# Experts' rows are loaded in 32-row blocks and turned by VectorE

## The edit

The rows are loaded in four DMAs for each expert: the j-th takes features 64j to 64j+63 of all 160 rows to partitions 32j to 32j+31, as five blocks of 32 rows. One transposing instruction of VectorE, which turns 32x32 blocks, writes `xdT` from it. Partition p of `xdT` then holds features 2p and 2p+1 in place of p and p+128, so w1 is loaded in that order, and the products that gather expert 0 read their rows with a stride of two. TensorE's transposes and one of the two PSUM banks for them fall away.

```diff
             def load_w1(e, i):
-                sp.dma_start(w1_sb[i][:], w1[e].rearrange("(k p) f -> p k f", p=P)).then_inc(w1_in[i], 16)
+                sp.dma_start(w1_sb[i][:], w1[e].rearrange("(p k) f -> p k f", k=KD)).then_inc(w1_in[i], 16)
...
             def load_rows(e, i):
-                sp.dma_start(q_rows[i][:], queue[bass.ts(e, CAP), 0:D].rearrange("(s p) c -> p s c", p=SR)
-                             ).then_inc(rows_in[i], 16)
+                for j in range(P // BLOCK):
+                    sp.dma_start(q_blocks[i][j * BLOCK:(j + 1) * BLOCK],
+                                 queue[bass.ts(e, CAP), j * KD * BLOCK:(j + 1) * KD * BLOCK
+                                       ].rearrange("(s r) c -> r s c", r=BLOCK)).then_inc(rows_in[i], 16)
...
-            def take_xd(e, i, first):
-                dve.wait_ge(xdT_ready, e + 1)
+            def turn_xd(turn, i, first):
+                e = NQ * turn + i
+                loads = turn + (1 if i > 0 else 0)
+                dve.wait_ge(rows_in[i], 16 * (P // BLOCK) * loads)
                 if not first:
 
                     dve.wait_ge(hidden_ready, 3 * e - 3)
-                dve.tensor_copy(xdT[i % 2][:], ps_xdT[i % 2][:, 0:KD * CAP].rearrange("p (k c) -> p k c", c=CAP)
-                                ).then_inc(xdT_taken, 1)
+                dve.transpose(xdT[i % 2][:].rearrange("p k (s r) -> p s k r", r=BLOCK),
+                              q_blocks[i][:].rearrange("p s (r k) -> p s k r", k=KD)).then_inc(xdT_taken, 1)
...
             def dispatch(n, ts):
 
+                turned = rows[n % 2][:, :, 0:D].rearrange("p t (m k) -> p t k m", k=KD)
                 for t in ts:
                     pe.wait_ge(at_slot_ready[n % 2], t + 1)
                     for k in range(KD):
-                        last = pe.matmul(ps_xdT[0][:, k * CAP:(k + 1) * CAP], rows[n % 2][:, t, k * P:(k + 1) * P],
+                        last = pe.matmul(ps_xdT[:, k * CAP:(k + 1) * CAP], turned[:, t, k],
...
-            def xdT_of(turn, i, first):
-                e = NQ * turn + i
-                pe.wait_ge(rows_in[i], 16 * turn + 16)
-                if not first:
-                    pe.wait_ge(xdT_taken, e - 1)
-                for k in range(KD):
-                    for s in range(2):
-                        last = pe.transpose(ps_xdT[i % 2][:, k * CAP + s * SR:k * CAP + (s + 1) * SR],
-                                            q_rows[i][:, s, k * P:(k + 1) * P], ident[0:SR, 0:SR])
-                last.then_inc(xdT_ready, 1)
...
                 first_product(turn, i, first)
                 second_product(turn, i, first)
-                if first:
-                    xdT_of(0, 1, True)
                 first_product(turn, i + 1, False)
-                if not (late and i == 2):
-                    ahead = (turn, 2) if i == 0 else (turn + 1, 0)
-                    for k in range(2):
-                        xdT_of(ahead[0], ahead[1] + k, False)
                 rest_product(turn, i, first)
```

More of the change, by code:

```diff
@@ L58, in flamingo_kernel @@
     REST = CAP - P
+    BLOCK = 32
     ROW = 2 * D + 2
@@ L158, in flamingo_kernel @@
         w2_sb = [sb(f"w2_{i}", [P, KF, D]) for i in range(2)]
-        q_rows = [sb(f"q_rows{i}", [SR, 2, D]) for i in range(NQ)]
+        early_rows = sb("early_rows", [SR, 2, D])
+        q_blocks = [sb(f"q_blocks{i}", [P, CAP // BLOCK, KD * BLOCK]) for i in range(NQ)]
         base = [sb(f"base{i}", [P, 2, ROW - D]) for i in range(NQ)]
@@ L174, in flamingo_kernel @@
         route_home, count_home = ps_wide, ps_wide
-        ps_hidden, ps_y, ps_xdT, ps_rest = bank[0:3], bank[3], (bank[4], bank[7]), (bank[5], bank[6])
+        ps_hidden, ps_y, ps_xdT, ps_rest = bank[0:3], bank[3], bank[4], (bank[5], bank[6])
         pool_waited, dve_waited = sem("pool_waited"), sem("dve_waited")
@@ L189, in flamingo_kernel @@
         w2_in = [sem(f"w2_in{i}") for i in range(2)]
+        early_in = sem("early_in")
         rows_in = [sem(f"rows_in{i}") for i in range(NQ)]
@@ L353, in _ @@
                         sp.wait_ge(sent, 16 * T)
-                    sp.dma_start(q_rows[0][:], queue[0:CAP, 0:D].rearrange("(s p) c -> p s c", p=SR)
-                                 ).then_inc(rows_in[0], 16)
+                    sp.dma_start(early_rows[:], queue[0:CAP, 0:D].rearrange("(s p) c -> p s c", p=SR)
+                                 ).then_inc(early_in, 16)
                 shift_v(b, 1)
@@ L512, in scatter @@
                 if n == LAST - 1:
-                    pool.wait_ge(rows_in[0], 16)
+                    pool.wait_ge(early_in, 16)
                 pool.sem_inc(pool_waited, 1)
@@ L1192, in _, with take_first_xd @@
             weights_of(LAST, 1, step=5)
-            def take_xd(e, i, first):
-                dve.wait_ge(xdT_ready, e + 1)
+            def take_first_xd():
+                dve.wait_ge(xdT_ready, 1)
+                dve.tensor_copy(xdT[0][:], ps_xdT[:, 0:KD * CAP].rearrange("p (k c) -> p k c", c=CAP)
+                                ).then_inc(xdT_taken, 1)
+            def turn_xd(turn, i, first):
+                e = NQ * turn + i
+                loads = turn + (1 if i > 0 else 0)
+                dve.wait_ge(rows_in[i], 16 * (P // BLOCK) * loads)
                 if not first:
                     dve.wait_ge(hidden_ready, 3 * e - 3)
-                dve.tensor_copy(xdT[i % 2][:], ps_xdT[i % 2][:, 0:KD * CAP].rearrange("p (k c) -> p k c", c=CAP)
-                                ).then_inc(xdT_taken, 1)
+                dve.transpose(xdT[i % 2][:].rearrange("p k (s r) -> p s k r", r=BLOCK),
+                              q_blocks[i][:].rearrange("p s (r k) -> p s k r", k=KD)).then_inc(xdT_taken, 1)
             def take_place(turn, i):
@@ L1229, in pair @@
                 if first:
-                    take_xd(e + 1, 1, True)
+                    turn_xd(0, 1, True)
                 take_y(e, i)
@@ L1233, in pair @@
                 if not (late and i == 2):
-                    for ahead in (2, 3):
-                        take_xd(e + ahead, ahead, False)
+                    ahead = (turn, 2) if i == 0 else (turn + 1, 0)
+                    for k in range(2):
+                        turn_xd(ahead[0], ahead[1] + k, False)
                 take_rest(e, i)
@@ L1238, in pair @@
                 take_y(e + 1, i + 1)
-            take_xd(0, 0, True)
+            take_first_xd()
             for i in (0, 2):
@@ L1427, in queued_xdT @@
             def queued_xdT():
-                pe.wait_ge(rows_in[0], 16)
+                pe.wait_ge(early_in, 16)
                 pe.wait_ge(probsT_taken[0], B * UNITS // 2)
+                turned = early_rows[:].rearrange("p s (m k) -> p s k m", k=KD)
                 for k in range(KD):
                     for s in range(2):
-                        pe.matmul(ps_xdT[0][:, k * CAP + s * SR:k * CAP + (s + 1) * SR], q_rows[0][:, s, k * P:(k + 1) * P],
+                        pe.matmul(ps_xdT[:, k * CAP + s * SR:k * CAP + (s + 1) * SR], turned[:, s, k],
                                   ident[0:SR, 0:SR], start=(k == 0 and s == 0), stop=False, skip_group_check=True)
             def dispatch(n, ts):
+                turned = rows[n % 2][:, :, 0:D].rearrange("p t (m k) -> p t k m", k=KD)
                 for t in ts:
```

## The program it belongs to

```python
dispatch = jnp.einsum('sec,sd->ecd', sec_mask.astype(tokens.dtype), tokens)
h = jax.nn.gelu(jnp.einsum('ecd,edf->ecf', dispatch, w1))
expert_out = jnp.einsum('ecf,efd->ecd', h, w2)
out = jnp.einsum('sec,ecd->sd', combine_weights.astype(tokens.dtype), expert_out)
```

## Where the time went without the edit

| | |
|---|---|
| time, median of 3 runs | 337.23 us (337.13 to 337.45) |
| span of the profiled execution | 337.6 us |
| TensorE products busy | 309.0 us (92%) |
| TensorE weight loads busy | 253.2 us (75%) |
| VectorE busy | 204.5 us (61%) |
| ScalarE busy | 172.9 us (51%) |
| GpSimd busy | 149.9 us (44%) |
| DMA packets | 42071, 60.54 MB; 3705 under 512 B |

### Profiler output for the unedited kernel

How to read it: one execution, slowest core, us unless ns; L and a number is a source line. 1 busy time by engine, 2 the same in 40 slices (tenths; PEclk the granted TensorE clock), 3 DMA queues, 4 the chain that set the end, 5 groups by cost and what they waited for, 6 DMA issues and landing times.

```text
span 337.6 us, 8490 instructions
## 1 busy us (share of the span) xinstructions
PE 309.0 (92%) x2823; PEld 253.2 (75%) x2823; DVE 204.5 (61%) x980; ACT 172.9 (51%) x651; POOL 149.9 (44%) x181
## 2 busy tenths in 40 slices
PE   8769879999999899898898999999999999999990
PEld 4438747886678775777586889898989989898970
DVE  2787789899999989999974160514224150606040
ACT  2488999998999999999312111111111102121110
POOL 6378566776696746757364112121313131211122
PEclk9987999999999999999999999999999999999997
DMA  7911397019212541113053757897979886989700
GB/s 214 305 46 23 120 376 227 3 42 289 102 64 89 185 159 64 65 47 93 2 187 123 218 198 270 252 360 219 359 219 326 261 300 191 324 266 304 249 18 12
DMA packets 42071, 60.54 MB, mean 179 GB/s; under 512 B 3705, under 2 KB 32913, under 8 KB 42033
## 3 DMA queue, kind: packets, MB, share of 16 engines
q1 hardware_dynamic: 38928, 53.28, 49.1%
q0 software_dynamic: 2560, 6.25, 4.9%
q10 hardware_dynamic: 544, 0.52, 0.5%
HBM read 44.60 MB, written 14.19 MB: 174 GB/s over the span
## 4 chain that ended last, share of the span: by engine, by line
PE 61%; ACT 15%; DVE 14%; issue 5%; POOL 2%; DMA 1%; DVEq 0%; SPq 0%; POOLq 0%; ACTq 0%
PE bank L1661 21%; PE bank L1674 17%; ACT probs L662 10%; PE bank L1687 4%; DVE probs L864 3%; PE bank L1346 3%; PE bank L1293 3%; DVE rows L939 2%; PE bank L1334 2%; PE bank L1315 2%; PE bank L1304 2%; ACT q_par L636 2%; ACT probsT L675 2%; DMA x_all<-in_x_dram 1%; PE bank L1645 1%
## 5 line engine op out<-in xcount | busy, mean ns | idle before, releaser
L662 ACT ACTIVATE probs<-probs,low 128x128 f32<-128x128 f32 x256 | 99.2, 401 | 2.5 <-DVE low L864 2.5
L500 POOL TENSOR_TENSOR probs<-probs,r_total 128x512 f32<-128x512 f32 x64 | 66.5, 1051 | 31.1 <-DVE r_total L873 30.6
L1661 PE MATMUL bank<-xdT,w 128*128 128x160 f32 x512 | 72.3, 299 | 1.6 <-DVE xdT L1199 1.0
L1661 PEld LDWEIGHTS bank<-xdT,w 128*128 128x128 f32 x512 | 71.1, 190 | 2.9 <-issue 2.2
L864 DVE CUSTOM_DVE_ANT_0 probs<-bank,mask_now 128x128 f32<-128x128 f32 x256 | 57.2, 283 | 5.5 <-PE bank L1334 5.0
L662 ACT ACTIVATION_READ_ACCUMULATOR probs<-probs,low 128x1 f32 x256 | 51.6, 202 | 0.0
L794 ACT ACTIVATE w_raw<-bank 128x480 f32<-128x480 f32 (+1 forms) x24 | 12.6, 526 | 68.6 <-PE bank L1661 53.8
L594 POOL DMA_INDIRECT out_dram<-base,place x16 | 15.7, 980 | 57.6 <-DVE place L1205 55.2
L585 POOL DMA_INDIRECT out_dram<-base,place x16 | 14.0, 876 | 61.3 <-DVE base L1212 51.9
L1222 DVE SCALAR_TENSOR_TENSOR base<-bank,base 128x256 f32<-128x256 f32 x16 | 7.7, 484 | 53.6 <-PE bank L1674 53.6
L794 ACT ACTIVATE x_all<-bank 128x480 f32<-128x480 f32 (+1 forms) x24 | 12.6, 526 | 50.9 <-PE bank L1661 50.9
(11 more groups left out here) (128 smaller groups left out, 485.5 us busy)
## 6 DMA issues: line engine op xcount, KB each, us to landing
w<-in_L_ffn_w_dram SPq DMA_DIRECT2D x32, 1024.0 KB, 7.4
expert_queue<-empty_row SPq DMA_DIRECT2D x1, 5140.0 KB, 17.5
q_rows<-expert_queue SPq DMA_DIRECT2D x16, 160.0 KB, 3.4
base<-expert_queue SPq DMA_DIRECT2D x16, 129.0 KB, 4.7
ctx_rows<-in_ctx_dram SPq DMA_DIRECT2D x4, 512.0 KB, 9.4
out_dram<-rows SPq DMA_DIRECT2D x4, 512.0 KB, 6.2
x_all<-in_x_dram SPq DMA_DIRECT2D x3, 512.0 KB, 7.6
v_shift<-v SPq DMA_DIRECT2D x12, 128.0 KB, 2.3
```

The lines of the kernel that those rows point to most:

```text
L500: pool.tensor_tensor(probs[:, i % NP_], probs[:, i % NP_], r_total[:, i % NP_].unsqueeze(2).to_broadcast([P, PAIRS, 2 * WINDOW]), ALU.mult ...
L662: last = act.activation(probs[:, i % NP_, j], probs[:, i % NP_, j], ACT.Exp, scale=-1.0, bias=low[:, i % NP_, j:j + 1], accum_out=total[:, ...
L1661: last = pe.matmul(ps_hidden[m][:, c * CAP:(c + 1) * CAP], w1_sb[i % 2][:, k, f * P:(f + 1) * P], xdT[i % 2][:, k], start=(k == 0), stop=( ...
```

## Measured

Run time went down by 0.91%.

The change made the kernel faster: 334.04 us (333.65 to 335.87, 5 runs) against 337.25 us (337.13 to 338.12, 5 runs), ratio 0.9909 with a 95% interval of 0.9890 to 0.9929. That is about 3.1 us less, 2.4 to 3.7.

The account below looks back on a forecast made before the run. The prediction took TensorE to bound the experts' products. Its sum was 337.2 - 4.55 (turns) - 0.4 (expert 1's single turn) + 1.5 (loads) = about 333.7 us, range 330.8 to 341.

Parts of the forecast that it names:

- The prediction's first step: In the experts' products from 182.5 us, run in pairs, TensorE is the bound and hardly idles.
- seven slots: TensorE's eight turns of queued rows in each later pair, 0.65 us each time, all on the path: 4.55 us won.
- The single turn of expert 1: Before expert 1's product at 191.44 us, this turn ends in a 0.63 us wait; 0.4 us counted as won.
- the later issues: Rows and base of the first experts are issued later, so only 0.4 us of expert 1's turn counts as won.
- The charge for the loads: Four row issues per expert instead of one make w1 some 0.3 us late; 1.5 us charged for six pairs in all.
- a spare time of 1.56 us: In a later pair, w1 has 8.96 us from issue to need, of which the median landing takes 7.4 us.
- The step that failed for the later pairs: In the later pairs, w1's landing was taken as the median 7.4 us of the 8.96 us from issue to need.
- The delay: In a later pair, three more issues cost w1 1.2 us and the missing turns take 0.65 us more.
- The rival that did not come: More packets fill transfer engines; 1 to 1.5 us new wait in seven pairs gives about 341 us; slower had chance 0.30.

## Afterwards

### Why the prediction was right, and where its terms were not

**The main cause.** The kernel became faster by 0.9% because TensorE, which hardly waits in the experts' stage (1.6 us in all in the kernel before), no longer spends a slot on turning rows in each pair of experts. With idle transposes put back in that place, and everything else as after the change, the ratio to the kernel before went from 0.9909 to 1.0034, the median span from 332.3 to 335.8 us (335.6 before the change), and the six pairs behind the first took 109.40 us instead of 106.08. Loading w1 in the old order changed nothing (0.9912). The prediction's first step, that TensorE bounds this stage and that its turns are on the path, held.

**The size of the slot.** The prediction counted 0.65 us for each of seven slots, 4.55 us, from the start of the turns to the start of the next product. Of this 0.09 us stays: from the start of the second expert's product with w1 to what follows it, there are 248.72 - 244.28 = 4.44 us in the kernel after, where the turns had come after 250.51 - 246.16 = 4.35 us. So taking the turns out gave back 0.56 us in a pair. The six pairs behind the first became 3.22 us shorter, 0.54 each.

**The single turn of expert 1.** TensorE had turned the rows of expert 1 by themselves, ahead of its product in the first pair, and the prediction counted 0.4 us for that as won. Expert 1's product began 190.05 - 181.91 = 8.14 us after expert 0's, where it was 191.44 - 182.49 = 8.95: 0.81 us. VectorE in the kernel after, just before that product:

```profile
189.33 0.14 DVE L1216 CAST place<-base 32x1 uint32<-32x1 f32 x1 [7.57 <-DMA base<-expert_queue]
...
189.46 0.49 DVE L1211 STREAM_TRANSPOSE xdT<-q_blocks 128x320 f32<-128x320 f32 x1
```

VectorE takes the places of expert 0 from its base first, and that base landed 189.33 - 181.91 = 7.42 us into the pair, where it was 6.15 before. Expert 1's product stands 190.05 - 186.33 = 3.72 us behind the one before it, where a later pair has 3.45. So the prediction was right that the later issues would take something of this gain, but it was 0.27 us of 1.08.

**The charge for the loads: near in sum, wrong in place.** The prediction charged 1.5 us over six later pairs, since three more issues ahead of w1 and a shorter pair would use up a spare time of 1.56 us and leave w1 some 0.3 us late in each. (Six times 0.3 is 1.8, not 1.5.) No later pair waits. The kernel after has one wait for w1, 201.05 - 199.99 = 1.06 us (spaced as in the other pairs, the waiting product would have begun at 199.99). It is in the first pair, where w1 of expert 2 stood behind the rows of experts 1 to 3 and four experts' bases in SyncE's line of issues and went out 5 us later than before. With that load issued first the wait was gone and the first pair fell from 19.14 to 18.41 us. With the kernel before given only the four-part loads of rows, the cost was 1.5 us, again in the first pair alone, while the six others took 109.30 us as before.

The step that failed for the later pairs is the landing time. The prediction took 7.4 us, the page's median for all loads named `w`. That row pools w1 and w2. The kernel before, its w1 loads alone (issue durations in ns, then issue to landing, us):

```profile
L307 SPq DMA_DIRECT2D w<-in_L_ffn_w_dram x12: 383/390/1744, 211.4 to 307.4; - x12
...
DMA to landing us min/median/max: 5.1/5.9/7.1
```

The trace has the landing of six of these twelve, and they are the ones that matter, the w1 load for the first product of the next pair. w1 landed in 5.9 us in the middle case, so that 8.96 us from issue to need would leave about 3 us to spare. The slowest, 7.1 us, is that of the very pair which the prediction read; there 1.9 us were spare. The delay was forecast well on the whole: 1.2 us for the issues and 0.65 for the shorter pair, 1.85 in all. Between the kernels the six pairs lost 1.2 to 2.9 us from issue to need, 1.9 in the mean; in the pair shown 8.96 - (254.14 - 246.63) = 1.45. So 6.7 to 7.5 us were left in the kernel after, and that was enough, as no pair waits. Its own trace lacks the landing of these six loads; in the three kernels that differ from it by idle turns, by w1 issued first and by w1 in the old order, they landed in 5.0 to 7.0 us.

**The rival that did not come.** The prediction's way to the other side was that four times as many packets fill the transfer engines, which it read as 0.96 busy already. That was the busiest of nine stretches of 15 us. From 218 to 308 us, in stretches of 18 us, they were busy 0.83 to 0.87 before and 0.86 to 0.91 after, and no pair there was bound by its loads. With only the four-part loads added the main queue carried 46848 packets instead of 38928, and took 49.8% of 16 engines' 338.4 us, 2696 us of engine time, against 2652. That is 44 us over 16 engines, 2.8 us each in the whole kernel, and no later pair was longer for it. The Trainium skill, "DMA: Bandwidth & Descriptors", section Specifications, asks for at least 512 B in a transfer for line rate. The rows' pieces are 256 B; the runs don't show a line rate, only that the finer pieces moved no later pair.

**The sum.** In the traces: 3.22 us in six pairs, and in the first pair 0.81 + 0.56 (its slot) - 1.06 (its wait), about 0.30 in all: 3.52 us. The prediction's terms come to 4.55 + 0.4 - 1.5 = 3.45. That these agree is in part luck: the seven slots were counted 0.77 us too high (3.78 in the traces), the single turn 0.41 too low and the charge 0.44 too high, and these cancel. Timed: 3.1 us, 2.4 to 3.7; the median spans of the timed runs differ by 3.3 us (335.6 to 332.3). The two profiles differ by 4.1 us (337.6 to 333.5), 0.58 of it ahead of the first expert's product. There a wait of TensorE for `xdT` was 0.96 us in the profile of before and 0.24 in those of all other kernels; the rows that the change loads anew are issued only behind the start of that product (185.23 us against 182.49 before), so this is hardly the change's, though no run isolates it.

### What to carry to other kernels

- Where one engine runs without waits, work taken from it is worth nearly its slot, however small (0.56 of 0.65 us here), and an engine with idle time can take it: turning on VectorE cost 0.51 us where the copy had cost 0.49. The Trainium skill, "VectorE: DVE Perf Modes", section The three transpose paths, says that VectorE's turn works in 32x32 blocks only and writes to SBUF. This case agrees: with a load that arranges the blocks, one such instruction was enough for the 128x320 of an expert.
- One DMA split in four costs its issues, and they cost where many follow each other: 1.5 us in the first pair and nothing in the later ones. Look at what is queued behind them at the start of a stage, and issue first what is needed first.
- Before spare time is taken from a pooled landing time, split the group by line and look at the spread: 7.4 us pooled loads of w1 that landed in 5.1 to 7.1 us with loads of w2 that took 7.6 to 9.6.

### What the runs showed of the hardware

- Loading the rows in pieces of 256 B, 7920 packets more, went with 44 us more of engine time on the main queue, about 5.6 ns for each. This is rough: three kernels with the very same loads (after, with idle turns, with w1 issued first) show 2663, 2680 and 2686 us.
- Loading w1 in runs of 8 KB instead of two of 4 KB took 2048 packets away. With the short runs the queue took 2707 us of engine time (50.9% of 16 x 332.4 us), 21 to 44 more than in the three kernels with the long ones. It moved no time.
- VectorE's transposing instruction, read with a stride of two, took 0.51 us for 128x320 float32, about as much as a copy of the same size from PSUM, 0.49.
